# A spline graph convolution on one core: the middle stage's products with 66 weight columns on the whole array, into one accumulator of 64 partitions

## The chip, the core and the metric

The kernel runs on one core of a Trainium2 chip. Its engines work side by side and meet through semaphores: TensorE (PE; its weight loads are listed as PEld), VectorE (DVE), ScalarE (ACT), GpSimd (POOL) and SyncE (SP), and DMA queues. The metric is the time of one execution in microseconds, as the median of three runs.

## What is computed

A graph of 3125 nodes and 50000 edges, sorted by destination. First an attention layer with four heads and a GRU, then a spline convolution in three parts: a first one from the node degrees (64 features), a second one from 64 to 64 features, a small MLP that gives each node a shift of three coordinates, and a last convolution with the shifted positions. The part that matters here is the second convolution and what is done with its result:

```
def spline_conv(x, row, col, basis, idx, W, b):
    z = jnp.einsum('ni,kio->nko', x, W).reshape(N * K, Fout)
    gathered = z[col[:, None] * K + idx]
    msg = jnp.einsum('es,eso->eo', basis, gathered)
    out = jax.ops.segment_sum(msg, row, num_segments=N)
    deg = jax.ops.segment_sum(jnp.ones_like(msg[:, 0]), row, num_segments=N)
    return out / jnp.maximum(deg, 1.0)[:, None] + b
...
h = jax.nn.elu(spline_conv(h, row, col, basis, idx, stn2_w, stn2_b))   # 64 -> 64, K = 125
h = jax.nn.elu(h @ stn3_w + stn3_b)
t = h @ stn4_w + stn4_b
```

## The kernel before

The program has five stages with a barrier between them: sort (`build_sort`), send (`build_send`), middle (`build_mid`), nodes (`build_nodes`) and last (`build_last`). Nodes are laid out in 25 chunks of 126 (NC, CN), edges in sections of 128 x 21 slots (P, BPC), a section belonging to one chunk. This run has 25 sections, in three groups of 7 blocks each (NGR, GB).

**The middle stage** does two things per section. For the convolution, GpSimd fetches the source nodes' rows with 21 indirect DMAs (L1196), one per block; before each group of seven it waits for that group's index column (`index_set`, copied by ScalarE in `indices`, L1207) and for the row buffer to be free (`mixed_set`). VectorE builds the spline basis (L1049, L1051) and mixes rows with one-hots (L1370, in `mix`). TensorE sums per block into 125 x 384 (`sums_of`, L1263), ScalarE copies the sums to SBUF (L1236), and then `products` (L1267) runs over the 64 input features: 64 matmuls with 125 rows of contraction, 64 weight columns `w2[:, i, :]` and 126 moving columns. Even features go to partitions 0 to 63 of bank 3, odd ones to partitions 64 to 127, so there are two half results. VectorE adds the 128 x 126 bank to `acc2` (`add_products`, L1380). In each f32 matmul the trace shows two records; a transpose leaves one.

Beside it runs the attention on the edges in destination order, two of its sections at a time. In the first 13 sections (the loop over `pairs`) it finds maxima: VectorE masks (`mask_el`), TensorE turns (`turn_el`, L1285) between the sums of group 0 and group 1, VectorE reduces (L1406). In the other 12 (the loop over `halves`) it sums: VectorE makes the destination one-hots after the mix of group 1 (`destinations`, L1383), TensorE turns them as the first step of its own work on that section (`turn_one_hots`, L1292), which comes behind the products of the section before,, spreads (`spread`, L1302) after the sums of group 0, and attends (`attend`, L1314) before the products. ScalarE's `turned_out` (L1220) stands ahead of its `convolve` in these sections, so the index columns of the next section, for which GpSimd waits, come only after TensorE's turn.

TensorE's order is written out: maxima half `sums 0, turn_el, sums 1, sums 2, products`; sums half `turn_one_hots, sums 0, spread, sums 1, sums 2, attend, products`. The weights come with one DMA on SyncE's queue (L1165). VectorE clears `acc` (L1349); GpSimd clears `gacc` after the first section's fetches (L1200).

**The node stage** works in seven rounds q of up to four chunks. In `add_halves` (L1615) TensorE turns the inverse degrees into rows (L1620, up to four matmuls) and adds the two halves of `acc2` with the 128 x 64 matrix `k.stack2` (L1625), which is two identities one above the other. ScalarE copies the inverse degrees (`row_out`, L1584), VectorE multiplies (`average`, L1687), ELU, `layer3` (L1634), `layer4` (L1641). Between these stand the gate products of the GRU (`gates`, L1610) and their use on VectorE (`gates_out`, L1670 to L1676). TensorE's order in round q is `gates(2q+2), layer3(q), add_halves(q+2), gates(2q+3), layer4(q-1)`, ahead of them `add_halves(0), add_halves(1), gates(0), gates(1)`.

`k.stack2` is also the step by which `k.stack4` is made at the start of the send stage (L943, L944); the last stage uses `k.stack4` alone (L1937).

## Time and profile before

| | |
|---|---|
| median of three runs | 3317.98 us (3314.23 to 3321.89) |
| profiled execution | 3321.0 us |
| its span, first to last instruction | 3319.2 us |
| PE busy | 2009.9 us (61%) |
| PEld busy | 1529.2 us (46%) |
| DVE busy | 1741.6 us (52%) |
| ACT busy | 575.7 us (17%) |
| POOL busy | 2348.5 us (71%) |
| mean granted TensorE clock | 0.918 |

Busy shares are means over five stages that have different limits, so they are read stage by stage. The middle stage runs from about 1487 to 2410 us of the span, the node stage from there to about 2545. In a line of a timeline stand the start, the duration, engine, line of the kernel, operation, output<-inputs, shape, how many were merged, and in brackets the idle time before it with what ended it. In a merged line the duration runs from the first start to the last end, so it holds the latency of the last record; start to start of neighbouring lines is the time that the queue needed.

### The profile page before, as it was taken

Reading aid. Unit: us, or ns where it says so; the run is one execution under the profiler, and the core shown is the slowest. Engines: PE = TensorE matmul, PEld = TensorE weight load, DVE = VectorE, ACT = ScalarE, POOL = GpSimd, SP = SyncE. Lnnn points to the kernel's source line nnn. Section 1 sums busy time; section 2 is a strip of 40 time slices with the busy share of each in tenths; the row PEclk is TensorE's granted clock in tenths of the full one; section 3 lists DMA queues with packets and bytes.
Section 4 is the critical chain, followed back from the end, with each engine's and each line's share of the span. In section 5 each row is a group of like instructions: output and inputs, shape, how many; then the busy total and the mean of one; then the engine's idle time right before and its main releaser. Section 6 shows DMA issues by size and latency. Waiting matters only on the chain. (4 is left out here: it accounts for less than half of the span.)

```text
span 3319.2 us, 43244 instructions
## 1 busy us (share of the span) xinstructions
PE 2009.9 (61%) x12477; PEld 1529.2 (46%) x12477; DVE 1741.6 (52%) x4539; ACT 575.7 (17%) x1502; POOL 2348.5 (71%) x2021
## 2 busy tenths in 40 slices
PE   5432322253444444426999999999983655666655
PEld 5332322243444444424555556666653544544444
DVE  8876666642333333334655665565356555555553
ACT  4100000000000000002232332332211222222221
POOL 5288888886777777768888887777302777777774
PEclk9999999999999999999999999999955777777777
DMA  4332223200000000012121212112101111111111
GB/s 173 104 100 64 64 64 70 59 4 11 15 14 15 15 14 15 14 34 63 42 52 43 52 33 53 41 41 53 30 0 18 17 16 15 16 17 17 16 16 14
DMA packets 112114, 125.44 MB, mean 38 GB/s; under 512 B 54640, under 2 KB 86633, under 8 KB 111923
## 3 DMA queue, kind: packets, MB, share of 16 engines
q0 software_dynamic: 63200, 36.72, 8.1%
q1 hardware_dynamic: 41616, 74.21, 7.8%
q10 hardware_dynamic: 7232, 13.85, 1.2%
q14 instruction: 50, 0.41, 0.0%
q8 instruction: 16, 0.26, 0.0%
HBM read 99.02 MB, written 27.72 MB: 38 GB/s over the span
## 5 line engine op out<-in xcount | busy, mean ns | idle before, releaser
L1196 POOL DMA_INDIRECT mid_rows<-h1rows,mid_index x525 | 682.0, 1299 | 194.5 <-issue 151.0
L1848 POOL DMA_INDIRECT last_rows<-node,last_index x525 | 574.1, 1094 | 298.6 <-issue 159.7
L856 POOL DMA_INDIRECT drows<-load,posd x525 | 527.8, 1005 | 167.2 <-issue 159.3
L453 POOL DMA_INDIRECT slots<-rec,srow x400 | 495.9, 1240 | 180.9 <-issue 180.9
L1913 PE MATMUL last_bank<-last_mixed,last_bas 128*125 128x192 f32 x1050 | 297.6, 460 | 293.1 <-DVEq L1995 292.9
L1274 PE MATMUL mid_bank<-mid_sums,w 125*64 125x126 f32 x3200 | 458.4, 472 | 7.4 <-ACT mid_sums L1236 7.4
L914 PE MATMUL send_bank<-oh,bas 128*126 128x6 f32 x1050 | 228.0, 356 | 315.1 <-DVE bas L987 315.1
L1913 PEld LDWEIGHTS last_bank<-last_mixed,last_bas 128*125 128x125 f32 x1050 | 264.9, 277 | 323.9 <-issue 299.6
L502 PE MATMUL sort_bank<-pg_hi,oh_loT 75*125 75x7 bf16 x800 | 171.5, 248 | 378.1 <-DVEq L624 378.1
L1263 PE MATMUL mid_bank<-mid_mixed,mid_bas 128*125 128x384 f32 x1050 | 357.9, 495 | 68.3 <-DMA w<-in_L_gnn_stn_w_dram 59.2
L914 PEld LDWEIGHTS send_bank<-oh,bas 128*126 128x126 f32 x1050 | 225.8, 336 | 333.4 <-DVE bas L987 333.4
L1274 PEld LDWEIGHTS mid_bank<-mid_sums,w 125*64 125x64 f32 x3200 | 294.2, 164 | 165.2 <-ACT mid_sums L1236 15.4
L502 PEld LDWEIGHTS sort_bank<-pg_hi,oh_loT 75*125 75x125 bf16 x800 | 170.1, 229 | 380.9 <-DVEq L624 380.9
L1370 DVE TENSOR_TENSOR mid_mixed<-mid_oh,mid_rows 128x2688 f32<-128x2688 f32 x75 | 222.4, 2966 | 215.6 <-DMA mid_rows<-h1rows,mid_index 215.5
L1236 ACT COPY mid_sums<-mid_bank 125x384 f32<-125x384 f32 x525 | 251.2, 479 | 302.2 <-PE mid_bank L1263 301.5
L1263 PEld LDWEIGHTS mid_bank<-mid_mixed,mid_bas 128*125 128x125 f32 x1050 | 195.3, 191 | 210.8 <-DMA w<-in_L_gnn_stn_w_dram 59.4
L1880 ACT COPY last_sums<-last_bank 125x192 f32<-125x192 f32 x525 | 167.5, 319 | 526.3 <-PE last_bank L1913 523.7
L634 DVE SCALAR_TENSOR_TENSOR oh_lo<-blkrow,blk_g,ltri 125x125 bf16<-125x125 f16 x800 | 221.1, 348 | 0.4
L975 DVE COPY load<-slot 128x7 f32<-128x7 f32 x75 | 13.0, 174 | 337.3 <-DMA drows<-load,posd 336.9
L505 PE MATMUL sort_bank<-pg_lo,oh_loT 75*125 75x7 bf16 x800 | 171.2, 247 | 0.0
L505 PEld LDWEIGHTS sort_bank<-pg_lo,oh_loT 75*125 75x125 bf16 x800 | 170.9, 230 | 0.0
L1982 DVE TENSOR_TENSOR last_pos<-moved,last_rows 128x21 f32<-128x21 f32 x75 | 14.4, 192 | 255.0 <-DMA last_rows<-node,last_index 255.0
(295 smaller groups left out, 2552.9 us busy)
## 6 DMA issues: line engine op xcount, KB each, us to landing
blkrow<-key_rows SPq DMA_DIRECT2D x32, 762.9 KB
drow<-drows SPq DMA_DIRECT2D x26, 798.0 KB
lorow<-key_rows SPq DMA_DIRECT2D x32, 457.8 KB
drows<-empty_d ACTq DMA_DIRECT2D x1, 10773.0 KB, 44.0
drows<-load,posd POOLq DMA_INDIRECT x525, 2.2
mid_rows<-h1rows,mid_index POOLq DMA_INDIRECT x525, 2.6
last_rows<-node,last_index POOLq DMA_INDIRECT x525, 2.5
slots<-rec,srow POOLq DMA_INDIRECT x400, 2.8
```

The source lines that it names most:

```text
L453: nc.gpsimd.indirect_dma_start(slots_dram[:, :], bass.IndirectOffsetOnAxis(ap=srow[h][:, t:t + 1], axis=0), rec[h][:, t, :], None).then_in ...
L502: nc.tensor.matmul(bank[4 + k][0:EP, t * HI:(t + 1) * HI], oh_loT[k][:, t * EP:(t + 1) * EP], pg_hi[k][:, t, :], start=True, stop=False)
L505: last = nc.tensor.matmul(bank[4 + k][0:EP, t * HI:(t + 1) * HI], oh_loT[k][:, t * EP:(t + 1) * EP], pg_lo[k][:, t, :], start=False, stop= ...
L856: nc.gpsimd.indirect_dma_start(drows_dram[:, :], bass.IndirectOffsetOnAxis(ap=posd[g][:, b:b + 1], axis=0), load[g][:, b, :], None, bounds ...
L914: last = nc.tensor.matmul(bank[4][0:K + 1, b * NB:(b + 1) * NB], bas[g][:, b - g * GB, :], oh[:, b, :], start=True, stop=True)
L1196: nc.gpsimd.indirect_dma_start(rows[g][:, b, :], None, h1_dram[:, :], bass.IndirectOffsetOnAxis(ap=t.index[g][:, b:b + 1], axis=0)).then_i ...
L1236: nc.scalar.copy(t.sums[:, b * NB:(b + 1) * NB, :].rearrange("k n f -> k (n f)"), bank[b % 3][0:K, 0:NB * HID]).then_inc(sum_set, 1)
L1263: nc.tensor.matmul(bank[b % 3][0:K, 0:NB * HID], t.bas[g][:, b - g * GB, :], t.mixed[g][:, b - g * GB, :, :].rearrange("p j f -> p (j f)") ...
L1274: last = nc.tensor.matmul(bank[3][at:at + HID, 0:CN], w2[:, i, :], t.sums[:, :, i], start=(i < 2), stop=(i >= HID - 2))
L1370: link(nc.vector.tensor_tensor(t.mixed[g][:, :, :, :], t.oh[:, g * GB:(g + 1) * GB, :].unsqueeze(3).to_broadcast([P, GB, NB, HID]), rows[g ...
L1848: nc.gpsimd.indirect_dma_start(rows[g][:, b, :], None, node3_dram[:, :], bass.IndirectOffsetOnAxis(ap=t.index[g][:, b:b + 1], axis=0)).the ...
L1913: nc.tensor.matmul(bank[b % 3][0:K, 0:NB * FEAT], t.bas[g][:, b - g * GB, :], t.mixed[g][:, b - g * GB, :, :].rearrange("p j f -> p (j f)" ...
```

## The change

The weights get two more columns of zeros at the end of each row, and each product reads 66 columns, its own 64 and the first two of the next slice. All 64 products of a section accumulate in the same 66 partitions of bank 3, of which VectorE adds the first 64 to an accumulator of 64 partitions. The matmul that added the halves in the node stage is gone, and the multiplication by the inverse degrees reads the accumulator in SBUF. GpSimd clears the two columns ahead of its first fetch, and TensorE waits for that as well. `k.stack4` is made by one reduction.

```diff
-    k.stack2 = sb("stack2", [P, HID])
...
-            link(nc.vector.tensor_tensor(k.stack2[:, :], k.ident[:, 0:HID], k.ident[:, HID:2 * HID], ALU.add))
-            link(nc.vector.tensor_tensor(k.stack4[:, :], k.stack2[:, 0:FEAT], k.stack2[:, FEAT:2 * FEAT], ALU.add))
+            link(nc.vector.tensor_reduce(k.stack4[:, :], k.ident[:, :].rearrange("p (q f) -> p f q", f=FEAT), AX_X, ALU.add))
...
-        w2 = sb("w2", [K, HID, HID])
+        w2 = sb("w2", [K, HID * HID + 2])
...
-            sp.dma_start(w2[:, :, :], a["L1_gnn_stn2_w"]).then_inc(w2_in, 16)
+            sp.dma_start(w2[:, 0:HID * HID], a["L1_gnn_stn2_w"].rearrange("k i o -> k (i o)")).then_inc(w2_in, 16)
...
+            nc.gpsimd.memset(w2[:, HID * HID:HID * HID + 2], 0.0).then_inc(clear_step, 1)
             fetch(0, True)
-            nc.gpsimd.memset(gacc[:, :, :], 0.0).then_inc(gacc_clear, 1)
+            nc.gpsimd.memset(gacc[:, :, :], 0.0).then_inc(clear_step, 1)
...
             pe.wait_ge(w2_in, 16)
+            pe.wait_ge(clear_step, 1)
...
                 for i in range(HID):
-                    at = i % 2 * HID
-                    last = nc.tensor.matmul(bank[3][at:at + HID, 0:CN], w2[:, i, :], t.sums[:, :, i],
-                                            start=(i < 2), stop=(i >= HID - 2))
+                    last = nc.tensor.matmul(bank[3][0:HID + 2, 0:CN], w2[:, i * HID:(i + 1) * HID + 2], t.sums[:, :, i],
+                                            start=(i == 0), stop=(i == HID - 1))
...
-                return nc.vector.tensor_tensor(sl, sl, bank[3][:, 0:CN], ALU.add)
+                return nc.vector.tensor_tensor(sl, sl, bank[3][0:HID, 0:CN], ALU.add)
...
-            dve.wait_ge(gacc_clear, 1)
+            dve.wait_ge(clear_step, 2)
...
-            def add_halves(q):
+            def turn_inv(q):
...
-                    nc.tensor.matmul(bank[7][0:HID, c * CN:(c + 1) * CN],
+                    last = nc.tensor.matmul(bank[7][0:HID, c * CN:(c + 1) * CN],
...
-                if q >= 2:
-                    pe.wait_ge(v_neg, q - 1)
-                nc.tensor.matmul(bank[4 + q % 2][0:HID, 0:width(q)], k.stack2[:, :],
-                                 acc[:, 4 * q:4 * q + width(q) // CN, :].rearrange("f c n -> f (c n)"),
-                                 start=True, stop=True).then_inc(halves_done, 1)
+                last.then_inc(inv_turned, 1)
...
-                dve.wait_ge(halves_done, q + 1)
                 dve.wait_ge(inv_row_set, q + 1)
...
-                    v[:, i, 0:w], bank[4 + i][0:HID, 0:w], inv_row[:, i, 0:w], ALU.mult))
+                    v[:, i, 0:w], acc[:, 4 * q:4 * q + w // CN, :].rearrange("f c n -> f (c n)"), inv_row[:, i, 0:w],
+                    ALU.mult))
...
-        with nc.sbuf_tensor("acc2", [P, NC, CN], F32) as acc, \
+        with nc.sbuf_tensor("acc2", [HID, NC, CN], F32) as acc, \
```

ScalarE's wait in `row_out` changes from the halves' sum to the turn of the inverse degrees; the order of TensorE's other work is the same.

## Rows read from the trace of the kernel before

**Rows 1.** Busy tenths of each engine in 40 slices of 83 us.

```profile
PE   5432322253444444426999999999983655666655
...
POOL 5288888886777777768888887777302777777774
```

**Rows 2.** TensorE's timeline, a section of the second half: start, us, what.

```profile
2183.49 0.44 PE L1292 MATMUL mid_bank<-ident,ohd 128*126 128x128 f32 x2
...
2188.28 0.73 PE L1302 MATMUL mid_bank<-bde,ohdT 126*128 126x168 f32 x4
2188.85 9.20 PE L1263 MATMUL mid_bank<-mid_mixed,mid_bas 128*125 128x384 f32 x28
2197.97 2.88 PE L1314 MATMUL mid_bank<-masked_el,drow 128*33 128x24 f32 x83
...
2200.72 18.26 PE L1274 MATMUL mid_bank<-mid_sums,w 125*64 125x126 f32 x127
2218.92 0.44 PE L1292 MATMUL mid_bank<-ident,ohd 128*126 128x128 f32 x2
```

**Rows 3.** GpSimd's groups, 1613:1951, then 2008:2361: busy us, mean ns, idle.

```profile
L1196 POOL DMA_INDIRECT mid_rows<-h1rows,mid_index x209 | 275.5, 1318 | 63.7 <-issue 59.1 <-ACT mid_index L1207 4.6
...
L1196 POOL DMA_INDIRECT mid_rows<-h1rows,mid_index x210 | 274.5, 1307 | 83.4 <-issue 61.0 <-ACT mid_index L1207 17.6 <-DVEq L1374 4.8
```

**Rows 4.** Timelines of GpSimd and VectorE in the second half.

```profile
2008.11 0.94 POOL L1196 DMA_INDIRECT mid_rows<-h1rows,mid_index  x1 [4.85 <-DVEq L1374]
...
2248.44 0.42 DVE L1383 TENSOR_TENSOR ohd<-iota_j,drow 128x252 f32<-128x252 f32 x1
...
2256.12 0.94 POOL L1196 DMA_INDIRECT mid_rows<-h1rows,mid_index  x1 [1.42 <-ACT mid_index L1207]
...
2360.22 0.94 POOL L1196 DMA_INDIRECT mid_rows<-h1rows,mid_index  x1 [0.30 <-issue]
```

**Rows 5.** Timeline of TensorE, one section of the first half.

```profile
1811.61 18.33 PE L1274 MATMUL mid_bank<-mid_sums,w 125*64 125x126 f32 x128 [0.57 <-ACT mid_sums L1236]
...
1834.48 1.04 PE L1285 MATMUL mid_bank<-ident,masked_el 128*126 128x128 f32 x8
1835.35 9.47 PE L1263 MATMUL mid_bank<-mid_mixed,mid_bas 128*125 128x384 f32 x28
1845.39 18.39 PE L1274 MATMUL mid_bank<-mid_sums,w 125*64 125x126 f32 x128 [0.57 <-ACT mid_sums L1236]
```

**Rows 6.** Timelines of VectorE and GpSimd, a mix and the fetch beside it.

```profile
1791.69 3.02 DVE L1370 TENSOR_TENSOR mid_mixed<-mid_oh,mid_rows 128x2688 f32<-128x2688 f32 x1 [4.84 <-DMA mid_rows<-h1rows,mid_index]
...
1792.96 2.56 POOL L1196 DMA_INDIRECT mid_rows<-h1rows,mid_index  x1 [0.30 <-issue]
```

**Rows 7.** Timeline of the node stage, one round.

```profile
2428.67 1.89 PE L1625 MATMUL n_bank<-acc,stack 128*64 128x504 f32 x2
2430.49 4.01 PE L1610 MATMUL n_bank<-wc,gacc 33*126 33x97 f32 x16
...
2432.76 0.16 DVE L1670 TENSOR_SCALAR n_rden<-n_bank 126x4 f32<-126x4 f32 x1 [4.81 <-PE n_bank L1610]
```

**Rows 8.** Timeline of TensorE in the last stage: products over four column tiles.

```profile
2855.84 5.44 PE L1925 MATMUL last_bank<-last_sums,last_w 125*32 125x126 f32 x64 [0.41 <-ACT last_sums L1880]
```

**Rows 9.** TensorE's timeline, then windows: us, busy by engine, clock.

```profile
1978.37 7.10 PE L1263 MATMUL mid_bank<-mid_mixed,mid_bas 128*125 128x384 f32 x16 [2.90 <-ACT mid_sums L1236]
...
1978.00:1982.00 4.00, 3.63 (x6) 2.05 (x7) 3.46 (x7) 2.13 (x6) 3.08 (x4) 0.57 0.10 17
```

**Rows 10.** Timelines of VectorE and TensorE at the end of the middle stage.

```profile
2364.18 2.96 DVE L1370 TENSOR_TENSOR mid_mixed<-mid_oh,mid_rows 128x2688 f32<-128x2688 f32 x1 [5.08 <-DMA mid_rows<-h1rows,mid_index]
...
2370.14 1.21 DVE L1439 TENSOR_TENSOR masked_el<-ohd,wexp 128x1008 f32<-128x1008 f32 x1 [0.47 <-ACT wexp L1224]
...
2378.64 18.26 PE L1274 MATMUL mid_bank<-mid_sums,w 125*64 125x126 f32 x127
```

**Rows 11.** Timeline of GpSimd: the first fetch of the middle stage.

```profile
1489.55 1.00 POOL L1196 DMA_INDIRECT mid_rows<-h1rows,mid_index  x1 [15.55 <-ACT mid_index L1207]
```

More of the change, by code:

```diff
@@ L1117, in build_mid @@
         gacc_set = sem("gacc_set")
-        gacc_clear = sem("gacc_clear")
+        clear_step = sem("clear_step")
         EW = BPC * 2 * HEADS
@@ L1546, in build_nodes @@
         inv_row_set = sem("inv_row_set")
-        halves_done = sem("halves_done")
+        inv_turned = sem("inv_turned")
         v_neg = sem("v_neg")
@@ L1579, in row_out @@
             def row_out(q):
-                act.wait_ge(halves_done, q + 1)
+                act.wait_ge(inv_turned, q + 1)
                 if q >= 2:
@@ L1643, in layer4 @@
                 last.then_inc(shift_done, 1)
-            add_halves(0)
-            add_halves(1)
+            turn_inv(0)
+            turn_inv(1)
             gates(0)
@@ L1652, in _ @@
                 if q + 2 < NQ:
-                    add_halves(q + 2)
+                    turn_inv(q + 2)
                 gates(2 * q + 3)
```

## The prediction

> **What bounds the kernel now.** I read the 40 slices first [rows 1]. The change touches the middle stage (slices 19 to 29) and the node stage (slices 30 and 31). In the middle stage TensorE shows 9 in every slice after the first and GpSimd shows 7 or 8: two engines are near their limit, and a shorter product helps only as far as the other one lets it. So the halves of the stage have to be read apart.
>
> Second half (12 sections): the TensorE timeline [rows 2] is one unbroken ring of 35.43 us (2183.49 to 2218.92) without a wait: one-hots and sums of block group 0 4.79, spread 0.57, sums of groups 1 and 2 9.12, attention 2.7, products 18.2. The ring repeats ten times within 0.1 us. GpSimd meanwhile waits once per section for an index column [rows 3, 4]. TensorE is the bound here.
>
> First half (13 sections): TensorE again has only a 0.57 us pause before the products, 33.8 us per section (1811.61 to 1845.39) [rows 5]. But GpSimd has no pause either. Over 1613 to 1951 its 209 row fetches are 275.5 us busy, and its idle time, 63.7 us, is 0.30 us per fetch [rows 3]; 339.2/209 x 21 = 34.1 us per section. A fetch takes 0.94 us alone, but 2.56 us when it starts within VectorE's 3 us mixing product [rows 6]; so this engine's pace is set by itself and by VectorE, not by TensorE. What VectorE does in these sections starts when rows land (the idle time before its mix is a DMA wait [rows 6]). I take the first half as bound by GpSimd, TensorE just fitting under it.
>
> The node stage is a ping-pong of TensorE and VectorE: VectorE waits 4.81 us for the gate products, and these stand in TensorE's queue behind the halves' sum [rows 7].
>
> **The change part by part.**
>
> Products. 64 products per section are 128 records, since each f32 matmul leaves two. Now a record costs 18.2/128 = 142 ns. The new record uses the whole array, 66 weight columns, 126 moving columns. The nearest rows at the same clock: the eight transposes (126 weight columns, 128 moving) take 0.87 us from their start to that of the sums [rows 5], 109 ns each; the spread (128 weight columns, 168 moving) takes 0.57 us for four [rows 2], 142 ns, which is the same per moving column as 107 ns for 126. So 109 ns, 13.9 us per section, 4.3 us less. Bounds: 85 ns, the last stage's products over four column tiles (5.44 us for 64 [rows 8]); above, 174 ns if the 66-column load were not hidden (worked out below). I take 109, since these two rows are whole-array records at this stage's clock.
>
> First half: worth nothing by itself. GpSimd's 33.8 to 34.1 us stay, and TensorE gets 4.3 us of gaps per section, part ahead of the maxima's transposes, the rest ahead of the sums of group 2. A gap of 2.90 us was followed by slow sums, 7.10 us for 16 (9.12 for 28 otherwise), at a granted clock of 0.57 over the first 4 us, between the levels 1.2 and 2.4 GHz [rows 9]; that is some 1.9 us lost. Gaps of this length may come here, but 1.9 us fits into 4.3.
>
> Second half: TensorE's ring falls to 35.4 - 4.3 = 31.1 us, and what is late next is GpSimd. Its present wait goes because the index column for the next section is copied by ScalarE after the destination one-hots are turned on TensorE, and those stand behind the products [rows 2, 4]. With the products 4.3 us earlier the turn comes at about 2250.0 in the section of [rows 4], still after VectorE's one-hot of destinations (done 2248.86), and the index 4.3 us ahead of 2256.12, where GpSimd resumed after 1.42 us of waiting. So the wait vanishes. Its size: from 2008.11 to 2361.16 GpSimd does 210 fetches in 353.1 us, of which 17.6 us are index waits of 9 times 0.30 us issue and the rest pure waiting, 14.9 us; the one at 2008.11 is 4.85, so 4.5 more [rows 3, 4]. Free-running: (353.1 - 14.9)/10 = 33.8 us per section, the same as in the first half, which I take as a sign that it is this engine's own pace. Gain on the last fetch: 19.4 us, it ends at 2341.8 instead of 2361.2.
>
> End of the stage. Now the last mix ends at 2367.14, but TensorE is behind: its last products start only at 2378.64 and end at 2396.8 [rows 10]. New: the mix ends at 2347.7, sums of group 2 take 4.7 us (to 2352.4; the attention weights are ready 4.2 us after the mix [rows 10], at 2351.9), attention 2.7, products 13.9: 2369.0. The stage ends 27.8 us earlier: 19.4 from GpSimd, 4.3 from the last products, the rest TensorE's backlog. With GpSimd at 34.1 or 33.4 instead of 33.8 us per section: 3 us less or 4 more; with a cold clock at the end up to 3 less.
>
> Node stage. The halves' sum goes: 1.82 us from its start to the gate products' [rows 7], six times, and a quarter of that, 0.45 us, for the last one, a quarter as wide. Two of them stand ahead of the first gates, the others each once in the ring layer 3, inverse degrees, halves' sum, gates, VectorE. VectorE's wait of 4.81 us is longer than 1.82, so all of it shortens the ring: 6 x 1.82 + 0.45 = 11.4 us. The least I allow is 7.8, if the two at the start are hidden. VectorE's average reads SBUF in place of PSUM, same width; I put it at nothing. ScalarE's copy of inverse degrees comes earlier, which nobody waits for later on.
>
> Nothing else is on a path: GpSimd's clearing of two columns comes before its first fetch, for which it waits 15.55 us anyway [rows 11]; if that cover were gone, a clear of two columns is shorter than one fetch, 0.94 us. TensorE's new wait for it lies behind its wait for the weights' transfer, whose size is unchanged. The accumulator's clear and add keep their length per partition. The reduction that builds the stack matrix takes the place of two short VectorE operations ahead of the send stage: under 0.5 us either way.
>
> Sum: 27.8 + 11.4 = 39.2 us. The profiled execution took 3321.0 us (span 3319.2 and 1.8 around it) and would take 3281.8; it lies 3.0 above the median 3318.0, so the median becomes 3278.8.
>
> **The rivals.**
> (a) Two waits change places: GpSimd still waits for the index because VectorE's destination one-hots, which follow its second mix, become the releaser, or VectorE's operations now fall so that more fetches are stretched. For it: this release is only 1 us behind. Against: GpSimd runs out of work only at 2254.7 (2256.12 less 1.42), 5.8 us after that one-hot [rows 4]. Then only the end (4.3 + 4.1) and the nodes count: about 3298.
> (b) The full-array record costs what the half one does, 142 ns: only the nodes gain, 3306. For it: today's record is not bound by its 126 moving columns either. Against: the rows at 109 and 142 ns. TensorE decides from 33.8 = 17.2 + 128 x, x = 130 ns, on.
> (c) GpSimd is not bound by itself, and its stretched fetches shrink when TensorE is ahead: then all 25 sections gain up to 4.3 us, 3318 - 107 - 11 = 3200. For it: the equal pace of the two engines in the first half. Against: GpSimd has no wait there beyond the 0.30 us per fetch [rows 3].
> (d) Slower: on the whole array a load isn't hidden behind the product before it, while two column halves hide each other's. The attention's record (33 weight columns, 24 moving) takes 2.7 us/83 = 33 ns [rows 2], so a 66-column load takes at most 65 ns, and the record 109 + 65 = 174 ns, 22.3 us per section. TensorE's rings grow by 4.1 us, 25 times: 102 - 11 = 91 us slower, 3409. It decides from 142 + 11.4/3.2 = 146 ns on (3200 records, 3.2 us per ns). Against: the transposes with 126 weight columns take 109 ns.
> The Trainium skill speaks for (d): "TensorE: Matmul & The Clock Gate", Part 3, says that a weight load overlaps matmuls in flight only when the row groups differ, and here all use the same rows; "TensorEngine Tiling (Array Packing)", Performance Considerations, recommends two column tiles for up to 64 weight columns, which this change gives up. By them the time would be that of (d); the trace disagrees with the first (109 ns with 126 columns loaded), and for the second shows 142 ns per half-array record, no doubling.
>
> **How the numbers follow.** Forecast 0.72, with its own range 3270 to 3291 (fetch pace, clock at the end, node bounds); (a) 0.11, in 3291 to 3308; (b) 0.06; (c) 0.06, in part or whole; (d) 0.05. The range 3265 to 3301 takes the forecast's bounds and most of (a). A measurement of this kernel can tell 0.2%, 6.6 us, from no change: faster than 3311 holds the forecast, (c), nearly all of (a) and most of (b), 0.91; within 0.2% 0.04; slower 0.05.
>
> **What would show it.** Products at about 13.9 us per section in both halves; TensorE gaps ahead of the transposes and of the sums of group 2; no index wait above 0.30 us on GpSimd in the second half, sections of 33.8 us in both; the last product ending near 2369; gates starting 1.8 us earlier in each round of the node stage. It would be wrong if the record costs above 130 ns, or if the fetches' stretches change with the new order of VectorE's work.

## The result and the profile after

The changed kernel takes **3520.3 us** (median, 3514.9 to 3521.5), the kernel before in the same comparison 3316.1 (3314.1 to 3321.9): ratio 1.061, 95% interval 1.0591 to 1.0628. It is 204 us slower; the forecast was 39 us faster, and the time lies above the whole range. The profiled execution took 3520.2 us, its span is 3518.4, 199.2 more than that of before.

The 40 slices of the changed kernel, now of 88 us each (compare [rows 1]):

```profile
PE   5432232245445444279999999999987366566566
...
POOL 5288887867777777687666645555500577777774
```

TensorE shows 9 from slice 19 to 29, and GpSimd, which had 7 and 8 in the middle stage, is down to 4 to 6 from slice 20 on. One engine is left at its limit. The timeline of TensorE (start, us, what; in brackets a wait) shows a section of the first half and one of the second:

```profile
1829.84 27.61 PE L1273 MATMUL mid_bank<-mid_sums,w 125*66 125x126 f32 x128 [0.57 <-ACT mid_sums L1235]
1857.27 4.70 PE L1263 MATMUL mid_bank<-mid_mixed,mid_bas 128*125 128x384 f32 x14
1861.81 1.04 PE L1284 MATMUL mid_bank<-ident,masked_el 128*126 128x128 f32 x8
1862.68 9.19 PE L1263 MATMUL mid_bank<-mid_mixed,mid_bas 128*125 128x384 f32 x28
1872.44 27.59 PE L1273 MATMUL mid_bank<-mid_sums,w 125*66 125x126 f32 x128 [0.57 <-ACT mid_sums L1235]
...
2338.46 0.40 PE L1291 MATMUL mid_bank<-ident,ohd 128*126 128x128 f32 x2
...
2343.21 0.73 PE L1301 MATMUL mid_bank<-bde,ohdT 126*128 126x168 f32 x4
2343.78 9.20 PE L1263 MATMUL mid_bank<-mid_mixed,mid_bas 128*125 128x384 f32 x28
2352.91 2.91 PE L1313 MATMUL mid_bank<-masked_el,drow 128*33 128x24 f32 x84
2355.74 27.60 PE L1273 MATMUL mid_bank<-mid_sums,w 125*66 125x126 f32 x128
2383.16 0.40 PE L1291 MATMUL mid_bank<-ident,ohd 128*126 128x128 f32 x2
```

These answer to [rows 5] and [rows 2]. One-hots, sums, transposes, spread and attention keep their lengths (9.19 against 9.47, 0.73, 9.20, 2.91). The products go from 18.2 to 27.4 us (1829.84 to 1857.27): 27.43/128 = **214 ns per record**, where I had 109. TensorE's ring is 42.6 us in the first half (1829.84 to 1872.44) and 44.7 in the second (2338.46 to 2383.16) without a wait beyond 0.57 us. The groups over the whole span say the same (busy us, mean ns of one, idle time and its releasers):

```profile
L1273 PE MATMUL mid_bank<-mid_sums,w 125*66 125x126 f32 x3200 | 690.0, 391 | 7.4 <-ACT mid_sums L1235 7.4
...
L1194 POOL DMA_INDIRECT mid_rows<-h1rows,mid_index x525 | 663.5, 1264 | 394.1 <-ACT mid_index L1206 237.5 <-issue 156.7
```

690.0 us of products over 3200 records, and GpSimd now waits 237.5 us for index columns, 70 and 103 us of it in the windows of [rows 3], where it waited 4.6 and 17.6. The clock is not the reason. In the windows of the two halves (us, busy by engine, granted clock, DMA share, GB/s) it is 1.00, the 2.4 GHz level:

```profile
1510.00:1966.00 456.00, 445.00 (x1866) 298.29 (x1866) 227.83 (x279) 114.64 (x263) 313.55 (x235) 1.00 0.16 39
1966.00:2576.00 610.00, 608.86 (x3353) 420.71 (x3352) 275.46 (x347) 150.76 (x358) 342.51 (x277) 1.00 0.15 34
```

The end of the middle stage and the node stage on the timelines of TensorE and VectorE:

```profile
2579.28 27.60 PE L1273 MATMUL mid_bank<-mid_sums,w 125*66 125x126 f32 x128
...
2619.83 1.91 PE L1619 MATMUL n_bank<-ident,inv_deg 126*64 126x126 f32 x8 [3.60 <-PEq L1058]
...
2633.49 1.94 PE L1619 MATMUL n_bank<-ident,inv_deg 126*64 126x126 f32 x8
2635.36 4.01 PE L1609 MATMUL n_bank<-wc,gacc 33*126 33x97 f32 x16
...
2637.64 0.16 DVE L1665 TENSOR_SCALAR n_rden<-n_bank 126x4 f32<-126x4 f32 x1 [3.14 <-PE n_bank L1609]
```

The node stage starts at 2619.83, before at 2409.91: 209.9 us later. That is 11 steps of the first half, 8.6 us longer each, 11 of the second, 9.2 longer, some 4 us where the halves start, 9.2 for the last products and 0.5 for the later start. From the first node product to the first slot load of the last stage it takes 125.9 us (to 2745.68) in place of 136.1 (2409.91 to 2546.00), 10.2 less. 209.9 - 10.2 = 199.7 is the growth of the span. VectorE's wait for the gates is 3.14 us where it was 4.81 [rows 7]. So the node stage did about what was forecast, and everything else sits in one number: the price of a product's record.

### The profile page after: what moved, and what is told of

The parts are those of the page before. It is cut to its first block and busy times, and to the rows that moved or that the text cites. A ratio compares the mean times of both kernels' runs of the same rounds, so it can differ in the third digit from the quotient of the medians.

```text
span 3518.4 us, 43214 instructions
## 1 busy us (share of the span) xinstructions
PE 2221.6 (63%) x12463; PEld 1727.3 (49%) x12463; DVE 1738.0 (49%) x4538; ACT 576.3 (16%) x1502; POOL 2327.9 (66%) x2022
## 5 line engine op out<-in xcount | busy, mean ns | idle before, releaser
L1194 POOL DMA_INDIRECT mid_rows<-h1rows,mid_index x525 | 663.5, 1264 | 394.1 <-ACT mid_index L1206 237.5
L1273 PE MATMUL mid_bank<-mid_sums,w 125*66 125x126 f32 x3200 | 690.0, 391 | 7.4 <-ACT mid_sums L1235 7.4
L1273 PEld LDWEIGHTS mid_bank<-mid_sums,w 125*66 125x66 f32 x3200 | 490.2, 154 | 204.4 <-ACT mid_sums L1235 15.4
L1920 PE MATMUL last_bank<-last_sums,last_w 125*32 125x126 f32 x1600 | 138.6, 529 | 10.2 <-ACT last_sums L1875 10.2
```

What stands on the lines that cost most here:

```text
L1194: nc.gpsimd.indirect_dma_start(rows[g][:, b, :], None, h1_dram[:, :], bass.IndirectOffsetOnAxis(ap=t.index[g][:, b:b + 1], axis=0)).then_i ...
L1273: last = nc.tensor.matmul(bank[3][0:HID + 2, 0:CN], w2[:, i * HID:(i + 1) * HID + 2], t.sums[:, :, i], start=(i == 0), stop=(i == HID - 1))
```

## The experiments

Three theories for the 214 ns. **A:** the moving operand is the limit. A product reads `t.sums[:, :, i]`, every 64th value of a partition, and such a stream runs at half the rate of neighbouring columns; the kernel before hid part of that by two column halves that stream side by side. **B** (my rival (d)): the weight load isn't hidden on the whole array, 109 + 105 ns. **C:** products that add to one accumulator, one after the other, wait for each other. Below, a time without an interval is one execution, unless more are named; the price of a record is read from its trace. In the code, `...` stands for what is left out.

### Neighbouring columns, everything else as changed

```diff
+  flat = t.sums[:, :, :].rearrange("k n f -> k (n f)")
...
-  ... w2[:, i * HID:(i + 1) * HID + 2], t.sums[:, :, i],
+  ... w2[:, i * HID:(i + 1) * HID + 2], flat[:, i * CN:(i + 1) * CN],
...
```

> The changed kernel with one difference: the 64 products of a section read their moving operand as 126 neighbouring columns of the sums (columns 126 i to 126 i + 125) in place of every 64th column. Number, shapes and weights of the products stay; the values are other ones, since each product now takes the wrong features. Theory A (a moving operand with a step of 64 values between its columns streams at half the rate): the record falls from 214 to about 109 ns, the products of a section from 27.5 to about 14 us, and the time to about 3280 us. Theory B (the load of the 66 weight columns is not hidden behind the product before, 109 + 105 ns) and theory C (products that add to one accumulator one after the other wait for each other): the record stays 214 ns and the time 3520 us.

3296.2 us. TensorE's timeline:

```profile
1917.61 14.04 PE L1274 MATMUL mid_bank<-mid_sums,w 125*66 125x126 f32 x128 [0.57 <-ACT mid_sums L1235]
1931.49 4.68 PE L1263 MATMUL mid_bank<-mid_mixed,mid_bas 128*125 128x384 f32 x14
...
1951.57 14.03 PE L1274 MATMUL mid_bank<-mid_sums,w 125*66 125x126 f32 x128 [0.57 <-ACT mid_sums L1235]
...
1980.42 8.28 PE L1263 MATMUL mid_bank<-mid_mixed,mid_bas 128*125 128x384 f32 x16 [3.99 <-ACT mid_sums L1235]
```

The products take 13.88 us (1917.61 to 1931.49), 108 ns per record with the same 66 weight columns and the same accumulator: A, and neither B nor C. The 109 ns of the prediction were right for columns that lie side by side. The step from section to section is 33.96 us: the bound is GpSimd's again. The time is 16 us above the theory's 3280; that is taken up below.

### 128 weight columns

```diff
...
-  ... bank[3][0:HID + 2, 0:CN], w2[:, i * HID:(i + 1) * HID + 2], t.sums[:, :, i],
+  ... bank[3][:, 0:CN], w2[:, i * HID:(i + 2) * HID], t.sums[:, :, i],
...
```

The cleared columns at the end of the weights grow from 2 to 64 with it.

> The changed kernel with weight slices of 128 columns in place of 66 (each slice runs on into the next one's values; the upper 64 partitions of the accumulator are not used), moving operand as it is, every 64th column. Theory A (step of the moving operand): record 214 ns as before, time 3520 us, since the moving columns are the same 126. Theory B (weight load not hidden): the load of 66 columns is the 105 ns above the 109, so 128 columns take about 204, the record is about 313 ns, the section's products 40 us, the time about 3830 us. Theory C (one accumulator): 214 ns.

3527.6 us. TensorE's group of products:

```profile
L1273 PE MATMUL mid_bank<-mid_sums,w 125*128 125x126 f32 x3200 | 695.8, 393 | 7.4 <-ACT mid_sums L1235 7.4
```

695.8/3200 = 217 ns; with 66 columns 690.0/3200 = 216. (Busy time holds the latency of a section's last record; from start to start the 216 are the 214 of above.) Nearly twice the weights cost 2 ns. B is out. The Trainium skill ("TensorE: Matmul & The Clock Gate", Part 3) says in its list of what overlaps that a weight load overlaps matmuls in flight only when the row groups differ. These all use the same rows, and the trace disagrees with that sentence: beside a stream of 214 ns, 62 columns more are hidden. Ahead of that list the same part names a second case, a load into the background weight buffer; no run here can show which buffer a load went to.

### The step of the moving operand, from 1 to 64 values

```diff
+                for i in range(0, 8):
+                    nc.tensor.matmul(bank[3][0:HID + 2, 0:CN], w2[:, i * HID:(i + 1) * HID + 2],
+                                     flat[:, i % 8:i % 8 + 1 * (CN - 1) + 1:1], start=(i % 8 == 0), stop=(i % 8 == 7))
+                for i in range(8, 16):
+                    nc.tensor.matmul(bank[3][0:HID + 2, 0:CN], w2[:, i * HID:(i + 1) * HID + 2],
+                                     flat[:, i % 8:i % 8 + 2 * (CN - 1) + 1:2], start=(i % 8 == 0), stop=(i % 8 == 7))
...
```

> The changed kernel with the 64 products of a section in eight groups of eight, each on a line of its own, that differ in the step of the moving operand's columns alone: 1, 2, 4, 8, 16, 32, 64 values, and in the last group a step of 64 with 63 columns in place of 126 (values are other ones; each group starts its accumulator anew). Theory A: 109 ns at step 1, 214 ns at step 64, the point between them where it rises is not known; 63 columns at step 64 take half of 214, 107 ns. Theory B and C: 214 ns in all groups of 126 columns; with 63 columns 55 + 105 = 160 ns by B.

3408.7 us. The lines are steps 1, 2, 4, 8, 16, 32, 64, then 64 with 63 columns:

```profile
1917.64 1.94 PE L1274 MATMUL mid_bank<-mid_sums,w 125*66 125x126 f32 x16 [0.57 <-ACT mid_sums L1235]
1919.42 1.97 PE L1276 MATMUL mid_bank<-mid_sums,w 125*66 125x126 f32 x16
1921.23 3.75 PE L1278 MATMUL mid_bank<-mid_sums,w 125*66 125x126 f32 x16
1924.80 3.84 PE L1280 MATMUL mid_bank<-mid_sums,w 125*66 125x126 f32 x16
1928.46 3.60 PE L1282 MATMUL mid_bank<-mid_sums,w 125*66 125x126 f32 x16
1931.88 3.62 PE L1284 MATMUL mid_bank<-mid_sums,w 125*66 125x126 f32 x16
1935.32 3.62 PE L1286 MATMUL mid_bank<-mid_sums,w 125*66 125x126 f32 x16
1938.76 1.93 PE L1288 MATMUL mid_bank<-mid_sums,w 125*66 125x63 f32 x16
1940.52 4.70 PE L1263 MATMUL mid_bank<-mid_mixed,mid_bas 128*125 128x384 f32 x14
```

From start to start, over 16 records: 111, 113, **223**, 229, 214, 215, 215 ns, and 110 for 63 columns. The rate falls between step 2 and step 4 and hardly changes after that; half the columns take half the time. A, with the place of the edge; a step of 3 was not run. The Trainium skill states this edge: "Advanced Engine Details and Errata", Memory Cachelines, says that SBUF has 16-byte lines and needs at least two hits on a line for full rate. A step of 2 four-byte values gives two hits and a step of 4 one; the trace agrees, 113 and 223 ns. The products' step of 64 was in the diff and in the code; this rule, read beside it, would have warned that rows with neighbouring columns do not give its price. The size of the loss, a factor of 2.0, is from this run.

### Why the kernel before paid only 142 ns

First one half alone:

```diff
...
-  ... bank[3][0:HID + 2, 0:CN], w2[:, i * HID:(i + 1) * HID + 2], t.sums[:, :, i],
+  ... bank[3][0:HID, 0:CN], w2[:, i * HID:(i + 1) * HID], t.sums[:, :, i],
...
```

> The changed kernel with weight slices of 64 columns, all of them to the first column half and one accumulator of 64 partitions (what the kernel before does for every second product); moving operand as it is. Result as in the reference. Theory A: the 142 ns of the kernel before came from two column halves that stream side by side, and one half alone is as slow as the whole array: 214 ns, 3520 us. Theory B (the load of weights beyond one half is what isn't hidden): 64 columns load like those of before, record 142 ns or less, time about 3306 us (3316 less the 10 us of the node stage). Theory C (one accumulator): 214 ns.

3521.2 us. TensorE's group of products:

```profile
L1273 PE MATMUL mid_bank<-mid_sums,w 125*64 125x126 f32 x3200 | 689.6, 391 | 7.4 <-ACT mid_sums L1235 7.4
```

689.6/3200 = 216 ns with 64 columns on one half. The half array is as slow as the whole one, so the 142 ns needed both halves. Then the products of the kernel before in another order, all even i first, then all odd:

```diff
-  for i in range(HID):
+  for n in range(HID):
+      i = n * 2 % HID + n // (HID // 2)
       at = i % 2 * HID
```

> The kernel before with its 64 products in another order: the 32 of the first column half one after the other, then the 32 of the second, in place of the two halves by turns. Same products, same step of the moving operand, same accumulator. If the 142 ns per record come from two neighbouring products that stream at the same time through the two column halves, each at the 214 ns of the slow step, the record goes to 214 ns, 27.4 us per section, and the time to about 3530 us (the 3520 of the changed kernel and 10 for the halves' sum). If 142 ns are what a product over half the columns costs by itself, the record stays 142 ns and the time 3318 us; the run with one column tile speaks against that.

3509.9 us. TensorE's timeline:

```profile
2167.97 26.73 PE L1275 MATMUL mid_bank<-mid_sums,w 125*64 125x126 f32 x128
2194.63 0.44 PE L1293 MATMUL mid_bank<-ident,ohd 128*126 128x128 f32 x2
```

26.66/128 = 208 ns. The same 64 products in the same two halves cost 208 ns in turn and 142 alternating: two neighbouring products run at the same time when they use different halves, a gain of 1.5. The changed kernel gave that up. C alone would give the same two results; it is out by the run with neighbouring columns, where one accumulator takes 108 ns. That different halves are needed, and not only different accumulators, is borne out by the transposes of [rows 5]: each has an output of its own, and on the whole array they take 109 ns, where two halves come down to 54 (next run). With the slow step no run separates the two. (208 against 214 is not explained.)

### Two halves at full rate

```diff
...
-  ... w2[:, i, :], t.sums[:, :, i],
+  ... w2[:, i, :], t.sums[:, :, :].rearrange("k n f -> k (n f)")[:, i * CN:(i + 1) * CN],
...
```

> The kernel before with neighbouring moving columns read from the sums as they lie (values are other ones), ScalarE's copy untouched: the price of two column halves in turn at full stream rate. 73 ns per record if they overlap by 1.5, 110 ns if not; time about 3306 us.

3296.8 us, one execution. The group of products:

```profile
L1274 PE MATMUL mid_bank<-mid_sums,w 125*64 125x126 f32 x3200 | 177.9, 272 | 7.4 <-ACT mid_sums L1236 7.4
```

177.9/3200 = 55.6 ns with each section's last latency, 272 ns; from start to start it is (177.9/25 - 0.272)/127 = **53.9 ns**, below both expected figures. By that measure one accumulator on the whole array took 108 ns, so without the slow step two halves gain 108/53.9 = 2.0. The Trainium skill ("TensorEngine Tiling (Array Packing)", Performance Considerations) gives two column tiles for up to 64 weight columns; the trace agrees, in full (2.0) with neighbouring columns and by 1.5 with the step of 64. In the prediction I had set this aside because I took 142 ns for the price of one half's record.

### The sums kept feature by feature

Here the products' columns are made neighbours by the layout, K x 64 x 126. First on the whole array, ScalarE writing with a step:

```diff
-  nc.scalar.copy(t.sums[:, b * NB:(b + 1) * NB, :].rearrange("k n f -> k (n f)"), bank[b % 3][0:K, 0:NB * HID])...
+  nc.scalar.copy(t.sums[:, :, b * NB:(b + 1) * NB].rearrange("k f n -> k n f"),
+                 bank[b % 3][0:K, 0:NB * HID].rearrange("k (n f) -> k n f", f=HID))...
...
-  ... w2[:, i * HID:(i + 1) * HID + 2], t.sums[:, :, i],
+  ... w2[:, i * HID:(i + 1) * HID + 2], t.sums[:, i, :],
...
```

> The changed kernel with the sums kept feature by feature (tile K x 64 x 126 in place of K x 126 x 64): ScalarE's copy out of PSUM writes them with a step, 126 values between neighbouring features, and each product then reads 126 neighbouring columns. Theory A (step of the moving operand): record 110 ns, 14.0 us of products per section, GpSimd is the bound again, and the time is that of the run with neighbouring columns, about 3296 us, as long as the copy stays under the 651 ns that TensorE takes for a block's sums (it is 479 ns now). If writing with a step makes the copy as much slower as it made the moving operand, 2 x 479 = 958 ns, ScalarE takes 21 x 958 = 20.1 us of a section, TensorE waits for it some 6 us per section, and the time is about 3330 to 3400 us.

**3293.1 us** (3292.3 to 3296.1), ratio to the kernel before 0.9921, 0.9904 to 0.9937. The products' record is 108 ns again, now with the right features. GpSimd's group in the second window of [rows 3], and ScalarE's copies over the span:

```profile
L1194 POOL DMA_INDIRECT mid_rows<-h1rows,mid_index x210 | 278.3, 1325 | 64.3 <-issue 62.8 <-ACT mid_index L1206 1.5
...
L1235 ACT COPY mid_sums<-mid_bank 125x384 f32<-125x384 f32 x525 | 397.7, 934 | 208.6 <-PE mid_bank L1263 207.7
```

GpSimd's index waits there fall from 17.6 to 1.5 us, and its pace is (278.3 + 64.3)/210 x 21 = 34.3 us per section. The copy does get slower: it lasts 934 ns on average in place of 479, close to the 958 of the bad case. But copies in a row overlap in the trace, so that the busy time is 397.7/525 = 758 ns per copy. These 21 x 0.758 = 15.9 us per section lie under GpSimd's 34, and the expected 3330 and more did not come.

The other way round, ScalarE reading PSUM with a step of 64 values:

```diff
-  nc.scalar.copy(t.sums[:, :, b * NB:(b + 1) * NB].rearrange("k f n -> k n f"),
-                 bank[b % 3][0:K, 0:NB * HID].rearrange("k (n f) -> k n f", f=HID))...
+  nc.scalar.copy(t.sums[:, :, b * NB:(b + 1) * NB],
+                 bank[b % 3][0:K, 0:NB * HID].rearrange("k (n f) -> k f n", f=HID))...
```

> The same with ScalarE's copy running the other way round: it reads PSUM with a step of 64 values and writes runs of 6 neighbouring values. Theory A gives 110 ns per record and about 3296 us here too. Which of the two copies is shorter is open: 479 ns each if a step costs ScalarE nothing, up to 958 ns if it halves its rate.

3297.4 us, two executions. The copies:

```profile
L1235 ACT COPY mid_sums<-mid_bank 125x384 f32<-125x384 f32 x525 | 254.0, 489 | 321.0 <-PE mid_bank L1263 319.9
```

489 ns on average where the plain copy takes 479: reading with a step costs ScalarE next to nothing here, while writing with one nearly doubles a copy's length and adds 58% of busy time. The kernel's time does not tell the two apart: this run's interval, 0.9915 to 0.9954, overlaps that of the one before.

Then the kernel before, with its halves, the layout and copy of the first of these and

```diff
...
-  ... w2[:, i, :], t.sums[:, :, i],
+  ... w2[:, i, :], t.sums[:, i, :],
...
```

> The kernel before (64 weight columns, two column halves in turn, halves added in the node stage) with the sums kept feature by feature as in the run before the last. If two column halves always stream side by side by the same factor (142 ns for two streams that take 214 alone, 1.5), the record falls to 110/1.5 = 73 ns, 9.3 us per section; if the overlap came only from the slow step, it is 110 ns as on the whole array, 14.0 us. In both cases GpSimd is the bound of the middle stage, so the time is the 3296 us of the whole array plus the 10 us of the halves' sum in the node stage, some 3306 us.

3296.8 us (3295.9 to 3304.1), ratio 0.9932, 0.9915 to 0.9949; expected were 3306. TensorE's timeline:

```profile
1849.82 7.10 PE L1274 MATMUL mid_bank<-mid_sums,w 125*64 125x126 f32 x128 [1.25 <-ACT mid_sums L1236]
...
1951.00 7.10 PE L1274 MATMUL mid_bank<-mid_sums,w 125*64 125x126 f32 x128 [1.25 <-ACT mid_sums L1236]
```

7.10/128 = 55.5 ns per record, the last latency included as above, and (1951.00 - 1849.82)/3 = 33.7 us per section. A product nearly four times as fast as that of the changed kernel gives the same section as one of 14 us. The intervals of the two layouts overlap, so the 10 us of the halves' sum can't be read from the times of this pair. In the traces they are there: the node stage starts at the same place (2395.87 here, 2395.92 on the whole array) and takes 134.5 us here to the last stage's first slot load (2530.4), 124.8 there (2520.7). But this traced execution is the longest of its four, 3304.1 us; why the other three lie at 3295.9 to 3297.6 is open.

### The node stage alone

```diff
...
-  v[:, i, 0:w], bank[4 + i][0:HID, 0:w], inv_row[:, i, 0:w], ALU.mult))
+  v[:, i, 0:w], acc[0:HID, 4 * q:4 * q + w // CN, :].rearrange("f c n -> f (c n)"), inv_row[:, i, 0:w],
+  ALU.mult))
...
-  nc.tensor.matmul(bank[4 + q % 2][0:HID, 0:width(q)], k.stack2[:, :],
-                   acc[:, 4 * q:4 * q + width(q) // CN, :].rearrange("f c n -> f (c n)"),
-                   start=True, stop=True).then_inc(halves_done, 1)
...
```

> The kernel before with the change's node stage alone: the halves' sum on TensorE is left out and VectorE's average reads the lower 64 partitions of the accumulator (the second half of the sum is left out of the result). Middle stage as before. The step of the prediction on the node stage says 11.4 us less, the traces of the two kernels so far 10.2 us less between the first node product and the last stage's first slot load; so 3306 to 3309 us. If the gain were taken back in the last stage, 3318 us.

3309.8 us against 3319.8, ratio 0.9970, 0.9960 to 0.9979. In its trace the node stage takes 124.9 us (2411.49 to 2536.38), before 136.1: 11.2 less, of the 11.4 forecast.

### The last stage too, and the end of the middle stage

The last stage's products read with a step of 32 over four column tiles (85 ns per record, [rows 8]). This run has the feature-major layout there too, and ScalarE's copies of both stages read with a step:

```diff
...
-  ... bank[3][at:at + FEAT, 0:CN], wt[:, i, :], t.sums[:, :, i],
+  ... bank[3][at:at + FEAT, 0:CN], wt[:, i, :], t.sums[:, i, :],
...
```

> The changed kernel with feature-major sums in the middle stage and in the last stage too (32 features, weight slices of 32 columns over four column tiles by turns, step of the moving operand 32 before and 1 now), ScalarE's copies reading PSUM with a step. Record of the last stage's products 84 ns before. If column tiles stream side by side without loss, 110/4 = 27 ns, at most the 55 ns measured for two halves; the products of a section then take 1.8 to 3.5 us in place of 5.4. The time: the last stage's TensorE waits for VectorE 292 us in all, so nothing but the last section's products, 2 to 4 us, is to be had; about 3293 us.

3291.9 us (3288.4 to 3295.8), ratio 0.9914, 0.9895 to 0.9932. The group:

```profile
L1920 PE MATMUL last_bank<-last_sums,last_w 125*32 125x126 f32 x1600 | 49.1, 276 | 10.3 <-ACT last_sums L1875 10.3
```

49.1/1600 = 31 ns with the last latency of each section, (49.1/25 - 0.276)/63 = 27 ns from start to start: the lower of the expected figures, and a fourth of the 108 of the whole array. The time hardly moves (3297.4 with the same middle stage, the intervals overlap), as TensorE waits for VectorE in that stage.

In this kernel the last products of the middle stage still start 11.6 us after the last mix, where the prediction had 7.4. The timelines of VectorE, ScalarE and TensorE there:

```profile
2357.49 2.96 DVE L1369 TENSOR_TENSOR mid_mixed<-mid_oh,mid_rows 128x2688 f32<-128x2688 f32 x1 [3.89 <-DMA mid_rows<-h1rows,mid_index]
...
2362.64 0.33 DVE L1435 TENSOR_TENSOR score<-score,mid_bank 128x168 f32<-128x168 f32 x1
...
2358.84 0.49 ACT L1235 COPY mid_sums<-mid_bank 125x384 f32<-125x384 f32 x1 [0.15 <-PE mid_bank L1263]
2363.06 0.34 ACT L1223 ACTIVATE wexp<-score 128x168 f32<-128x168 f32 x1 [3.73 <-DVEq L1436]
...
2363.83 5.42 PE L1263 MATMUL mid_bank<-mid_mixed,mid_bas 128*125 128x384 f32 x16 [3.09 <-ACT mid_sums L1235]
...
2372.02 14.04 PE L1273 MATMUL mid_bank<-mid_sums,w 125*66 125x126 f32 x128
```

VectorE's mix ends at 2360.45, but the sums go on only at 2363.83, after a wait of 3.09 us. ScalarE's next copies stand behind the exponentials (2363.06), which waited 3.73 us for VectorE's scores. This points to the order in ScalarE's queue. The last run starts from this kernel and moves the exponentials alone:

```diff
-                        if b == GB + 2 and i is not None:
+                        if b == 2 * GB + 2 and i is not None:
```

> The kernel with feature-major sums in both stages, and ScalarE's exponentials of the attention weights moved from behind the copy of block 9 to behind that of block 16 (order of ScalarE's queue alone). In the runs with fast products TensorE's last sums of a section wait 3 to 5 us for ScalarE's copies, and these stand behind the exponentials, which wait for VectorE's scores, 2.6 us behind its last mix. If that queue order is what holds the end of the middle stage, the wait ahead of the last sums falls to 1 us or less, the last products start some 7.5 to 8.5 us after the last mix in place of 11.6, and the time is 3 to 4 us under the 3291.9 of the kernel without the move, about 3288. If the end hangs on something else, or the exponentials then come too late, 3292 or more.

**3283.4 us** (3280.1 to 3285.9), ratio 0.9892, 0.9876 to 0.9909, the shortest time of all. The timelines of VectorE and TensorE at the same place:

```profile
2354.27 2.96 DVE L1369 TENSOR_TENSOR mid_mixed<-mid_oh,mid_rows 128x2688 f32<-128x2688 f32 x1 [5.17 <-DMA mid_rows<-h1rows,mid_index]
...
2357.42 4.78 PE L1263 MATMUL mid_bank<-mid_mixed,mid_bas 128*125 128x384 f32 x14 [0.23 <-DVEq L1373]
2362.12 2.91 PE L1313 MATMUL mid_bank<-masked_el,drow 128*33 128x24 f32 x84
2364.96 14.04 PE L1273 MATMUL mid_bank<-mid_sums,w 125*66 125x126 f32 x128
```

The wait is 0.23 us, the products start 2364.96 - 2357.23 = 7.7 us after the mix. That is 3.9 us less, what was expected of the move, and over the whole span these sums no longer wait for ScalarE's copies, where they had waited 29.0 us. The median fell by 8.5, twice the 3 to 4 expected. The node stage starts 7.2 us earlier (2391.80 against 2399.02), and the other 3.2 are an earlier last mix; of these, 2.8 were there at the stage's first fetch (1488.37 against 1491.12), so the move did not bring them.

## Why the prediction was wrong, step by step

**The bounds of before: right.** GpSimd sets the first half. With products of 18.3, 14.0 and 7.1 us the section takes 34.0, 34.0 and 33.7 us. TensorE sets the second half, where faster products did shorten it.

**The products' record: wrong, and with it sign and range.** "I take 109, since these two rows are whole-array records at this stage's clock." It was 214. The rows chosen, transposes and spread, come near the products in partitions and moving columns, load more weight columns and run at the same clock, but they read neighbouring columns, and the products read every 64th. The step alone doubles the price (108 or 111 to 215 ns). The upper bound, 174 ns, was built from a weight load and so left the true value out. Two rows of before pointed there: today's 142 ns did not follow from 126 columns on half the array, as I noted and left open, and the one whole-array row of that width cost 109.

**"142 ns per half-array record, no doubling": wrong.** One half alone costs 208 to 216 ns. The 142 were already the gain of two halves.

**Rival (d): right in its sign, wrong in its mechanism and size.** I gave it 0.05, and that slower came true is luck: its cause is not the one that acted. Its point, slower from 146 ns on, fits the runs (108 ns was faster, 214 slower), but no run tests it closely. The weight load is hidden (217 ns with 128 columns, 216 with 66); what the halves hid for each other was the slow stream. With 214 in place of 174 ns its own working gives rings 9.2 us longer, 25 times, 230 us less 11; the span grew by 199: the first section did not grow (42.4 to 42.6 us from its products to the next), those of the first half by 8.6, and the change of halves had some room.

**The node stage: right.** 11.4 forecast; 10.2 in the changed kernel, 11.2 alone.

**What costs nothing: right.** The first fetch starts at 1487.62, before at 1489.55 [rows 11], and the clear ahead of it took 0.10 us, after which GpSimd still waited 4.56 us for the index column. So the cleared columns held up nothing; the narrower add takes 0.28 us for 0.29.

**The middle stage with a product of 109 ns** can be read from the run with feature-major sums. The index waits all but vanished. Yet the node stage starts 14.0 us earlier (2395.92), not 27.8. Of the missing 13.8: the first fetch came 2.5 us later (1492.00); GpSimd's last fetch ended at 2350.37, 6.1 us later still than my 2341.8, at 34.3 us per section in place of 33.8, with 1325 ns per fetch for 1307; and the last products came 12.5 us after the mix, not 7.4, 5.2 us. The lines of TensorE there, first of the kernel before, then of the run with feature-major sums:

```profile
2370.53 5.42 PE L1263 MATMUL mid_bank<-mid_mixed,mid_bas 128*125 128x384 f32 x16 [0.50 <-ACT mid_sums L1236]
...
2360.15 6.00 PE L1263 MATMUL mid_bank<-mid_mixed,mid_bas 128*125 128x384 f32 x16 [2.95 <-ACT mid_sums L1235]
...
2368.92 14.03 PE L1273 MATMUL mid_bank<-mid_sums,w 125*66 125x126 f32 x128
...
2395.92 1.91 PE L1619 MATMUL n_bank<-ident,inv_deg 126*64 126x126 f32 x8 [3.60 <-PEq L1058]
```

That last step failed by a wait I did not see. In the kernel before TensorE really was behind there, with a wait of 0.50 us for ScalarE. With the shorter products the backlog went, but the sums then stood 2.95 us waiting for ScalarE's copies and went on only 3.8 us after the mix (which ended at 2356.37). The last run shows that ScalarE's queue order held them: with the exponentials moved, the last products came 7.7 us after the mix. So with the price right the forecast would still have been 14 us too low; the range's upper end, 3301, would have held. Why a fetch takes 18 ns more is not settled.

**Rivals (a), (b) and (c)** did not come about in the changed kernel. In the runs with fast products (a)'s new releaser did not appear; whether the 18 ns more per fetch are its other half, more stretched fetches, is the open question above. And (c) is out: 54 ns per record left the first half's section at 33.7 us.

## What to carry to other kernels

Before taking a matmul's price from another row, compare how its moving operand lies in the partition, besides shape and clock: here neighbouring columns and a step of 2 values ran twice as fast as every measured step from 4 to 64. When a record's price does not follow from its columns, settle that before changing it; here the odd 142 ns were two slow streams side by side. And a layout that makes columns neighbours can be had in the copy out of PSUM. Reading with the step there was the shorter copy, but ScalarE had room for either.

## What the runs showed of the hardware

- f32 moving operand, 126 columns, clock at 2.4 GHz: 111 ns per record at step 1, 113 at 2, 223 at 4, 229 at 8, 214 to 215 at 16 to 64.
- Column tiles by turns, from start to start: two halves 54 ns with neighbouring columns (2.0 times as fast as the 108 of one accumulator), 142 with step 64 (1.5 times as fast as 214); four tiles 27 ns with neighbouring columns (4.0 times), 85 with step 32 (with the last latency). One half alone, step 64: 208 to 216 ns.
- Weight columns: 217 ns per record with 128, 216 with 66, at step 64.
- ScalarE's copy of 125 x 384 from PSUM to SBUF: 479 ns plain, 489 reading with a step of 64 values, 934 writing with one of 126 (758 of busy time, as neighbours overlap).
- Shorter products brought gaps, and with them less clock: in the run with neighbouring columns the sums after a wait of 3.99 us took 8.28 us for 16 records at a granted clock of 0.50 over the first 4 us, where 14 without a wait took 4.68. From 1510 to 1966 the mean granted clock was 1.00 in the changed kernel, 0.95 with products of 14.0 us and 0.86 with two halves at 7.1, both with neighbouring columns: a mix of the levels 1.2 and 2.4 GHz.
